# Third layer of a four-layer graph network: the last row tile of both node norms made by VectorE, the order of the stage searched anew

## The chip, the cores and the metric

The kernel runs on one core of a Trainium2 chip. The metric is the device time of one execution in microseconds. One execution was also taken by the hardware profiler; its views give the start and length of every instruction on the engines TensorE (PE, its weight loads PEld), VectorE (DVE), ScalarE (ACT), GpSimd (POOL) and SyncE (SP), and what each waited for.

## The reference

Node rows x (100000 x 128) pass through four graph layers; each layer's input is a row norm. The third layer, cut to what matters:

```
h = relu(layernorm(x))                              # input of the layer
h = layernorm(h) * g1 + b1;  skip = h
ft = h @ W_attn;  e = sum(ft[src] * ft[dst]) per head
p = relu(h @ W_pool + b_pool);  pm = segment_max(p[src], dst)
gate_feat = h @ W_gself + pm @ W_gneigh + b_gate
h2 = elu(softmax-weighted sum of ft[src]) * gate @ W_hr + b_hr + skip
h2 = layernorm(h2) * g2 + b2
x = x + elu(h2 @ W_si + b_si) + h2
h = relu(layernorm(x))                              # input of the fourth layer
```

Only the 25000 edges' end nodes have a sum over edges. For every other node that sum is empty, so its h2 is bias and skip alone, and it can be computed without any edge.

## The kernel before

Tiles are 128 rows by 128 features of float32. Nodes come in blocks of 1024 rows, eight tiles (W = 8) of 128 rows; edges in groups of 512, four tiles (EW = 4). There are 49 edge groups. The stage that is changed is the first pass of the third layer, with names beginning with `l_` and `l2n_`. It handles in 49 lane turns one edge group and one node block each. Four lanes (U = 4) hold separate buffers.

Each engine has its own instruction queue and runs it in order. A helper, `pipeline`, writes these queues: a step is a function of the turn number n, and the table `AT` gives each step a number a.f. On the engine that owns the step, turn h runs all the engine's steps in the order of the fractions f, and each for item h - a. So `PM=2.013` says that in turn h VectorE does PM of item h-2, right after INDEX (0.000) of item h. The numbers set only the order within an engine; engines meet through semaphores. Below, "O_X3(h-3)" names a step with its item. The loop's body holds four turns.

Edge steps, in the order in which one item goes through them: INDEX (VectorE copies the row numbers), GATHER and GATHER2 (GpSimd issues four indirect DMAs each, 64 KB, into `l_xin`), TURN (TensorE transposes the eight tiles), GAIN (ScalarE, PSUM to `l_hT`, line 1987), FEAT (two products, lines 2026 and 2027), FS (ScalarE copies to `l_fs`, line 1995), PSUM (the pool product), POOL (ScalarE, `l_pool`, line 2001), PM (VectorE, a scan for the segment maximum, line 2067), PROD (VectorE, line 2057), EGSUM (TensorE, three products), EG (ScalarE). LOAD, STH, STF and STEG are their DMAs on SP's queue. TURN waits for the gathers; INDEX(n) waits only for the gathers of n-4.

Node steps, class `NodeOuts`, called here with `roots_on_act=True`, `x2_on_dve=True`, `product=False`: O_LOADN and O_LOADX load n2 and x2; O_GAIN and O_H2 (VectorE) form u; O_STATSH (VectorE) takes its statistics; O_GUESSH (ScalarE, three small instructions) and O_REFINEH (VectorE, three small ones) form the inverse root and the bias; O_NORMH (ScalarE, line 1029) writes nh = u * rstd + bias with one instruction for each of the eight tiles; O_TURNH (TensorE) transposes nh; O_YT (ScalarE); O_Z and O_Y (TensorE); O_EXPZ (ScalarE, into u); O_ELU (VectorE, line 1161); O_X3 (VectorE, two instructions, lines 1171 and 1177, the second adds x2 in SBUF); O_STATS3, O_GUESS3, O_REFINE3 and O_NORM3 do the same norm for x3 into n3; O_STO and O_ST3 store x3 and n3. nh, n3 and w have two buffers each, n2, u, x2 and x3 four.

Readers of a norm call `wait_rows`. The second layer uses the same class with `roots_on_act=False`; there GpSimd makes the root and the last tile of each norm and signals `last_ready`.

Order before, on the engines that the text speaks of:

```
VectorE: INDEX(h) PM(h-2) PROD(h-2) STATS3(h-3) REFINE3(h-4) REFINEH(h-1) ELU(h-2) GAIN(h) H2(h) X3(h-2) STATSH(h)
ScalarE: EXPZ(h-2) GAIN(h-1) NORMH(h-1) GUESS3(h-3) FS(h-1) EG(h-2) YT(h-1) POOL(h-2) NORM3(h-4) GUESSH(h)
TensorE: Y(h-3) EGSUM(h-3) FEAT(h-2) TURNH(h-2) PSUM(h-2) Z(h-2) TURN(h-1)
GpSimd:  GATHER(h-1) GATHER2(h-1)
SP:      LOADX(h) STF(h-2) STEG(h-4) LOADN(h) STH(h-4) STO(h-5) ST3(h-5) LOAD(h)
```

Of the kernel before, what the change touches and what calls it, by code (L numbers as in the profile page):

```python
# [21 lines left out]
W = 8  # L22
H = 4
EW = 4
EG = EW * P
U = 4
# [6 lines left out]
ALU = mybir.AluOpType  # L33
# [7 lines left out]
class Chain:  # L41
# [11 lines left out]
    def wait(self, n=None):  # L53

        self.eng.wait_ge(self.sem, self.before + (n or self.n))
# [79 lines left out]
def bass_gnn(nc, a, out):  # L135
# [33 lines left out]
    with ExitStack() as top:  # L169
# [358 lines left out]
        SUM, DIF, M2, NMEAN, VAR, EPS2, RSTD, NB = range(8)  # L528
# [395 lines left out]
        class NodeOuts:  # L924
# [7 lines left out]
            def __init__(self, name, phase, ctx, first, count, banks, gain_on_pool, n2_depth=4,  # L932
                         roots_on_act=False, x2_on_dve=False, product=True):
                def sem(n):
                    return phase.semaphore(f"{name}_{n}")

                def ring(n, depth, shape=(P, W, C)):
                    return [sb(f"{name}_{n}{k}", list(shape), F32, ctx) for k in range(depth)]

                self.first, self.count, self.gain_on_pool = first, count, gain_on_pool  # L940
                self.bh, self.by, self.b3 = banks
                self.tiles = W if roots_on_act else W - 1
                self.n2_depth, self.roots_on_act, self.x2_on_dve = n2_depth, roots_on_act, x2_on_dve
                self.sum_link, self.product = sem("sum_link"), product
                self.guessed, self.newton_link = ([sem(f"{n}{k}") for k in range(2)] for n in ("guessed", "newton_link"))
                self.n2, self.x2, self.u, self.x3 = ring("n2", n2_depth), ring("x2", 4), ring("u", 4), ring("x3", 4)
                self.nh, self.hTh, self.w = ring("nh", 2), ring("hTh", 2), ring("w", 2)
                self.n3, self.hT3 = ring("n3", 2), ring("hT3", 1 if product else 0)
                self.st = [ring(f"st{k}_", U, (P, W // 2, 6)) for k in range(2)]
                self.small = [ring(f"small{k}_", U, (P, 8, W)) for k in range(2)]  # L950
                self.var_ready, self.rstd_ready, self.rows_ready, self.last_ready, self.root_link, self.stats_link = (
                    [sem(f"{n}{k}") for k in range(2)]
                    for n in ("var_ready", "rstd_ready", "rows_ready", "last_ready", "root_link", "stats_link"))
                self.passed = sem("passed")
                (self.gain_ready, self.h2_ready, self.th_ready, self.yT_ready, self.z_ready, self.y_ready, self.exp_ready,
                 self.w_ready, self.x3_ready, self.t3_ready, self.hT3_ready, self.mm3_ready, self.out_ready) = (
                    sem(n) for n in ("gain_ready", "h2_ready", "th_ready", "yT_ready", "z_ready", "y_ready",
                                     "exp_ready", "w_ready", "x3_ready", "t3_ready", "hT3_ready", "mm3_ready",
                                     "out_ready"))
                self.n_loaded, self.x_loaded, self.n3_stored, self.out_stored = (  # L960
                    [sem(f"{n}{h}") for h in range(U)] for n in ("n_loaded", "x_loaded", "n3_stored", "out_stored"))
# [9 lines left out]

            def wait_rows(self, eng, k, value):
                wait(eng, self.rows_ready[k], value)
                if not self.roots_on_act:
                    wait(eng, self.last_ready[k], value)

            def rows_free(self, eng, i, h, k):
                at = i * U + h + 1
# [161 lines left out]
            def vector(self, v):  # L1140
                def stats(i, h, k, src, ready):
                    at = i * U + h + 1
                    st, sm = self.st[k][h], self.small[k][h]
                    v.wait_ge(ready, at)
                    self.wait_rows(v, k, at - U)
                    ch = Chain(v, self.stats_link[k], 1, at)
                    ch.link(pair_stats(v, st, src[h], W))
                    if not self.roots_on_act:
                        negative_mean(v, sm, st, W)
                    variance(v, sm, st, W).then_inc(self.var_ready[k], 1)  # L1150

                def form_h2(i, h):
                    v.wait_ge(self.gain_ready, i * U + h + 1)
                    v.tensor_tensor(self.u[h][:, :, :], self.u[h][:, :, :], wide(hrrows), ALU.add
                                    ).then_inc(self.h2_ready, 1)

                def elu(i, h):
                    at = i * U + h + 1
                    v.wait_ge(self.exp_ready, at)
                    wait(v, self.x3_ready, at - 2)  # L1160
                    v.scalar_tensor_tensor(out=flat(self.w[h % 2]), in0=flat(self.u[h]), scalar=1.0,
                                           in1=bk(self.bh, 2), op0=ALU.min, op1=ALU.max).then_inc(self.w_ready, 1)

                def form_x3(i, h):
                    at = i * U + h + 1
                    v.wait_ge(self.y_ready, at)
                    v.wait_ge(self.w_ready, at)
                    wait(v, *ring_at(self.out_stored, i, h, 4))
                    if not self.product:
                        self.wait_rows(v, 1, at - U)  # L1170
                    v.scalar_tensor_tensor(out=flat(self.x3[h]), in0=bk(self.by, 2), scalar=-1.0,
                                           in1=flat(self.w[h % 2]), op0=ALU.add, op1=ALU.add
                                           ).then_inc(self.sum_link if self.x2_on_dve else self.x3_ready, 1)
                    if self.x2_on_dve:
                        v.wait_ge(self.sum_link, at)
                        v.wait_ge(self.x_loaded[h], 16 * (i + 1))
                        v.tensor_tensor(flat(self.x3[h]), flat(self.x3[h]), flat(self.x2[h]), ALU.add
                                        ).then_inc(self.x3_ready, 1)

                def form_out(i, h):  # L1180
                    at = i * U + h + 1
                    v.wait_ge(self.mm3_ready, at)

                    self.wait_rows(v, 1, at)
                    v.scalar_tensor_tensor(out=flat(self.x3[h]), in0=bk(self.b3, 2), scalar=0.0, in1=flat(self.x3[h]),
                                           op0=ALU.max, op1=ALU.add).then_inc(self.out_ready, 1)

                steps = {"O_H2": form_h2, "O_STATSH": lambda i, h: stats(i, h, 0, self.u, self.h2_ready), "O_ELU": elu,
                         "O_X3": form_x3, "O_STATS3": lambda i, h: stats(i, h, 1, self.x3, self.x3_ready)}
                if self.product:  # L1190
                    steps["O_OUT"] = form_out
                if not self.gain_on_pool:
                    steps["O_GAIN"] = self.gain(v)
                if self.roots_on_act:
                    for k, n in ((0, "O_REFINEH"), (1, "O_REFINE3")):
                        steps[n] = lambda i, h, k=k: refine_root(
                            v, self.newton_link[k], i * U + h + 1, self.small[k][h], self.st[k][h], self.guessed[k],
                            self.rstd_ready[k])
                return steps

        with Phase(nc) as phase, ExitStack() as ctx:
# [478 lines left out]
        with Phase(nc) as phase, ExitStack() as ctx:  # L1680
# [6 lines left out]
            def sems(name):  # L1687
# [35 lines left out]
                      O_H2=0.000, O_STATSH=0.098, O_ROOTH=1.117, O_NORMH=0.752, O_TURNH=1.478, O_YT=1.286, O_Z=1.754,  # L1723
                      O_Y=1.804, O_EXPZ=1.920, O_ELU=2.047, O_X3=2.155, O_STATS3=2.161, O_ROOT3=3.590, O_NORM3=3.157,
# [169 lines left out]
        with Phase(nc) as phase, ExitStack() as ctx:  # L1894
# [29 lines left out]
            def second_bank(h):  # L1924
# [1 line left out]

            block = ctx.enter_context(nc.Block())

            AT = dict(INDEX=0.000, GATHER=1.395, GATHER2=1.946, LOAD=0.597, TURN=1.677, GAIN=1.368, STH=4.263, FEAT=2.166,
                      FS=1.588, STF=2.023, PROD=2.146, PSUM=2.274, POOL=1.915, PM=2.013, EGSUM=3.142, EG=2.715,  # L1930
                      STEG=4.138, O_LOADN=0.178, O_LOADX=0.000, O_GAIN=0.587, O_H2=0.666, O_STATSH=0.970, O_NORMH=1.458,
                      O_TURNH=2.272, O_YT=1.905, O_Z=2.436, O_Y=3.000, O_EXPZ=2.032, O_ELU=2.420, O_X3=2.847,
                      O_STATS3=3.251, O_NORM3=4.920, O_ST3=5.351, O_STO=5.275, O_GUESSH=0.979, O_REFINEH=1.312,
                      O_GUESS3=3.538, O_REFINE3=4.287)

            @block.sync
            def _(sp):
# [577 lines left out]
```

## Time and profile before

| | |
|---|---|
| runs shown, us | 3908.74, 3929.48, 3928.48; median 3928.48 |
| the profiled execution, us | 3932.53 |
| its span in the profile, us | 3930.8 |
| mean granted TensorE clock | 0.882 |
| busy over the span | PE 72%, DVE 79%, ACT 67%, POOL 63% |
| the stage that is changed | 2202 to 2900 us |

Busy shares over the whole span mix many stages, so they say little about this one; the views of a window do. In the rows below, times are microseconds from the start of the span unless marked ns. "x8" is a count of instructions merged into one row, and what stands in brackets is how long the engine sat idle before the row and what released it.

### The profile page before, as it was taken

Reading aid. Unit: us, or ns where it says so; the run is one execution under the profiler, and the core shown is the slowest. Engines: PE = TensorE matmul, PEld = TensorE weight load, DVE = VectorE, ACT = ScalarE, POOL = GpSimd, SP = SyncE. Lnnn points to the kernel's source line nnn. Section 1 sums busy time; section 2 is a strip of 40 time slices with the busy share of each in tenths; the row PEclk is TensorE's granted clock in tenths of the full one; section 3 lists DMA queues with packets and bytes.
Section 4 is the critical chain, followed back from the end, with each engine's and each line's share of the span. In section 5 each row is a group of like instructions: output and inputs, shape, how many; then the busy total and the mean of one; then the engine's idle time right before and its main releaser. Section 6 shows DMA issues by size and latency. Waiting matters only on the chain. (4 is left out here: it accounts for less than half of the span.)

```text
span 3930.8 us, 60955 instructions
## 1 busy us (share of the span) xinstructions
PE 2835.4 (72%) x15479; PEld 1909.1 (49%) x15479; DVE 3107.7 (79%) x7196; ACT 2649.5 (67%) x6247; POOL 2490.2 (63%) x2371
## 2 busy tenths in 40 slices
PE   3777774577888488888888688888838998878200
PEld 2444442355666366555556444444415776766200
DVE  5999996789999699999999589888867886777200
ACT  3989985477888678787787489888855776222000
POOL 4777772577777566666665567666603444777576
PEclk9999997688887799999999799999968999999655
DMA  3777775699887456565565478777746776999311
GB/s 119 258 243 251 246 242 171 197 268 269 287 284 254 158 184 203 188 197 188 197 195 185 163 245 261 260 245 248 251 143 226 262 260 214 390 394 395 128 44 41
DMA packets 396793, 880.16 MB, mean 224 GB/s; under 512 B 97063, under 2 KB 101784, under 8 KB 396640
## 3 DMA queue, kind: packets, MB, share of 16 engines
q1 hardware_dynamic: 336072, 787.90, 58.0%
q0 software_dynamic: 56448, 88.63, 8.9%
q10 hardware_dynamic: 4152, 2.28, 0.3%
q8 instruction: 44, 0.72, 0.1%
q14 instruction: 77, 0.63, 0.0%
HBM read 499.81 MB, written 381.94 MB: 224 GB/s over the span
## 5 line engine op out<-in xcount | busy, mean ns | idle before, releaser
L647 POOL DMA_INDIRECT l_xin<-t_n,l_index x392 | 451.2, 1151 | 230.7 <-issue 133.9
L647 POOL DMA_INDIRECT l_xin<-in_x_dram,l_index x392 | 446.8, 1140 | 167.3 <-issue 107.9
L647 POOL DMA_INDIRECT l_xin<-t_x,l_index x196 | 212.8, 1086 | 184.0 <-DVE l_index L636 137.7
L1611 POOL DMA_INDIRECT row_map<-edge_row,scat_i x196 | 208.4, 1063 | 161.4 <-POOLq L81 93.9
L2383 POOL DMA_INDIRECT l_xin<-t_n,maps_i x196 | 230.0, 1173 | 88.7 <-issue 48.9
L594 POOL TENSOR_TENSOR l2b_small<-l2b_small,half 128x4 f32<-128x4 f32 x98 | 98.5, 1005 | 291.7 <-DVE l2b_small L582 291.7
L1616 POOL DMA_INDIRECT maps_i<-row_map,ends_i x196 | 218.2, 1113 | 70.8 <-issue 65.2
L2392 POOL DMA_INDIRECT out_dram<-l_res,scat_i x196 | 192.9, 984 | 84.7 <-issue 62.1
L2410 ACT ACTIVATE l_nT<-ps 128x1024 f32<-128x1024 f32 x49 | 50.2, 1024 | 235.9 <-PE ps L2437 235.9
L594 POOL TENSOR_TENSOR l1n_small<-l1n_small,half 128x8 f32<-128x8 f32 x98 | 173.1, 1766 | 28.4 <-DVE l1n_small L582 27.1
L812 ACT ACTIVATE l0n_n<-l0n_u,l0n_small 128x128 f32<-128x128 f32 x392 | 156.0, 480 | 31.8 <-DVE l0n_small L716 31.5
L812 ACT ACTIVATE l0m_n<-l0m_x,l0m_small 128x128 f32<-128x128 f32 x392 | 156.1, 480 | 28.5 <-DVE l0m_small L716 28.1
L1083 POOL TENSOR_TENSOR l1n_u<-l1n_n,g1rows 128x1024 f32<-128x1024 f32 x49 | 115.3, 2352 | 74.3 <-DMA l1n_n<-t_n 74.3
L812 ACT ACTIVATE l0n_n<-l0n_x,l0n_small 128x128 f32<-128x128 f32 x392 | 155.5, 481 | 4.1 <-DVE l0n_small L716 4.1
L566 DVE BATCH_NORM_STATS2 l0m_st<-l0m_x 128x6 f32<-128x256 f32 x392 | 139.6, 418 | 23.0 <-DMA l0m_x<-in_x_dram 22.3
L1029 ACT ACTIVATE l2n_nh<-l2n_u,l2n_small 128x128 f32<-128x128 f32 x392 | 155.6, 483 | 0.0
L812 ACT ACTIVATE l0m_n<-l0m_u,l0m_small 128x128 f32<-128x128 f32 x392 | 155.4, 482 | 0.0
L1029 ACT ACTIVATE l2n_n<-l2n_x,l2n_small 128x128 f32<-128x128 f32 x392 | 155.3, 477 | 0.0
L1029 ACT ACTIVATE l1n_nh<-l1n_u,l1n_small 128x128 f32<-128x128 f32 x343 | 137.1, 481 | 15.8 <-POOL l1n_small L600 15.8
L566 DVE BATCH_NORM_STATS2 l0n_st<-l0n_x 128x6 f32<-128x256 f32 x392 | 139.3, 418 | 3.6 <-DMA l0n_x<-in_x_dram 3.4
L870 PEld LDWEIGHTS ps<-wres,l0m_hT 128*128 128x128 f32 x784 | 126.6, 253 | 29.0 <-issue 29.0
L870 PE MATMUL ps<-wres,l0m_hT 128*128 128x128 f32 x784 | 137.7, 347 | 0.0
(394 smaller groups left out, 9681.8 us busy)
## 6 DMA issues: line engine op xcount, KB each, us to landing
l0n_x<-in_x_dram SPq DMA_DIRECT2D x49, 512.0 KB, 5.2
hd_e<-l_hT SPq DMA_DIRECT2D x98, 256.0 KB, 4.8
t_x<-l0n_x SPq DMA_DIRECT2D x49, 512.0 KB
t_n<-l0n_n SPq DMA_DIRECT2D x49, 512.0 KB
l0m_x<-in_x_dram SPq DMA_DIRECT2D x49, 512.0 KB, 7.7
t_x<-l0m_x SPq DMA_DIRECT2D x49, 512.0 KB
t_n<-l0m_n SPq DMA_DIRECT2D x49, 512.0 KB
l1n_n<-t_n SPq DMA_DIRECT2D x49, 512.0 KB
```

Of the source, the lines that this page charges most:

```text
L566: ins = v.bn_stats(st[:, k, :], src[:, 2 * k:2 * k + 2, :].rearrange("p t c -> p c t"))
L594: g.tensor_tensor(sm[:, RSTD, t], sm[:, VAR, t], half[:, t], ALU.pow).then_inc(link, 1)
L647: g.indirect_dma_start(out=dst[:, w, :], out_offset=None, in_=table, in_offset=bass.IndirectOffsetOnAxis(ap=index[:, w:w + 1], axis=0), bo ...
L812: ins = act.activation(dst[h % 2][:, t, :], src[h][:, t, :], ACT.Identity, scale=sm[:, RSTD, t:t + 1], bias=sm[:, NB, t:t + 1])
L870: ins = pe.matmul(btile(t // 4, t % 4), self.hT0[0][:, t, :], wres0[:, :], start=False, stop=t % 4 == 3 and not self.sum_on_pe)
L1029: ins = act.activation(dst[h % 2][:, t, :], src[h][:, t, :], ACT.Identity, scale=sm[:, RSTD, t:t + 1], bias=sm[:, NB, t:t + 1])
L1083: eng.tensor_tensor(self.u[h][:, :, :], self.n2[h % self.n2_depth][:, :, :], wide(g1rows), ALU.mult).then_inc(self.gain_ready, 1)
L1611: g.indirect_dma_start(out=row_map, out_offset=bass.IndirectOffsetOnAxis(ap=scat_i[:, t:t + 1], axis=0), in_=edge_row[:, t:t + 1], in_offs ...
L1616: g.indirect_dma_start(out=smap_i[:, t:t + 1], out_offset=None, in_=row_map, in_offset=bass.IndirectOffsetOnAxis(ap=src_i[:, t:t + 1], axi ...
L2383: g.indirect_dma_start(out=xin[k % U][:, w, :], out_offset=None, in_=t_n3, in_offset=bass.IndirectOffsetOnAxis(ap=smap_i[:, t:t + 1], axis=0),
L2392: g.indirect_dma_start(out=out, out_offset=bass.IndirectOffsetOnAxis(ap=scat_i[:, t:t + 1], axis=0), in_=res[:, k, w * C:(w + 1) * C], in_ ...
L2410: act.activation(flat(nT[0]), node_banks(h), ACT.Relu).then_inc(nT_ready, 1)
```

## The change

In this stage ScalarE makes seven of the eight tiles of each norm, and VectorE makes the eighth in two new steps, O_LASTH and O_LAST3. Each waits for the root of its item, which VectorE itself finished, and for the buffer to be free. `wait_rows` now always waits for `last_ready` too. The numbers of the stage's `AT` are all new.

```
-                self.tiles = W if roots_on_act else W - 1
+                self.tiles = W - 1
...
                 wait(eng, self.rows_ready[k], value)
-                if not self.roots_on_act:
-                    wait(eng, self.last_ready[k], value)
+                wait(eng, self.last_ready[k], value)
...
+                    def last_rows(i, h, k, dst, src):
+                        sm = self.small[k][h]
+                        v.wait_ge(self.rstd_ready[k], i * U + h + 1)
+                        self.rows_free(v, i, h, k)
+                        v.tensor_scalar(dst[h % 2][:, W - 1, :], src[h][:, W - 1, :], sm[:, RSTD, W - 1:W],
+                                        sm[:, NB, W - 1:W], ALU.mult, ALU.add).then_inc(self.last_ready[k], 1)
+
+                    steps["O_LASTH"] = lambda i, h: last_rows(i, h, 0, self.nh, self.u)
+                    steps["O_LAST3"] = lambda i, h: last_rows(i, h, 1, self.n3, self.x3)
...
-            AT = dict(INDEX=0.000, GATHER=1.395, GATHER2=1.946, LOAD=0.597, TURN=1.677, GAIN=1.368, STH=4.263, FEAT=2.166,
-                      FS=1.588, STF=2.023, PROD=2.146, PSUM=2.274, POOL=1.915, PM=2.013, EGSUM=3.142, EG=2.715,
-                      STEG=4.138, O_LOADN=0.178, O_LOADX=0.000, O_GAIN=0.587, O_H2=0.666, O_STATSH=0.970, O_NORMH=1.458,
-                      O_TURNH=2.272, O_YT=1.905, O_Z=2.436, O_Y=3.000, O_EXPZ=2.032, O_ELU=2.420, O_X3=2.847,
-                      O_STATS3=3.251, O_NORM3=4.920, O_ST3=5.351, O_STO=5.275, O_GUESSH=0.979, O_REFINEH=1.312,
-                      O_GUESS3=3.538, O_REFINE3=4.287)
+            AT = dict(INDEX=0.000, GATHER=2.732, GATHER2=3.388, LOAD=2.150, TURN=2.313, GAIN=1.304, STH=2.940, FEAT=2.556,
+                      FS=1.748, STF=3.602, PROD=2.471, PSUM=2.852, POOL=2.235, PM=2.450, EGSUM=3.363, EG=2.694,
+                      STEG=4.559, O_LOADN=0.000, O_LOADX=0.848, O_GAIN=0.000, O_H2=0.057, O_STATSH=0.742, O_NORMH=1.371,
+                      O_TURNH=2.598, O_YT=1.925, O_Z=3.180, O_Y=3.230, O_EXPZ=2.285, O_ELU=2.578, O_X3=3.019,
+                      O_STATS3=3.463, O_NORM3=4.238, O_ST3=6.556, O_STO=5.223, O_GUESSH=0.504, O_REFINEH=1.051,
+                      O_GUESS3=3.301, O_REFINE3=3.752, O_LASTH=1.946, O_LAST3=4.898)
```

The order that follows from the new numbers:

```
VectorE: INDEX(h) GAIN(h) X3(h-3) REFINEH(h-1) H2(h) PM(h-2) STATS3(h-3) PROD(h-2) ELU(h-2) STATSH(h) REFINE3(h-3) LAST3(h-4) LASTH(h-1)
ScalarE: POOL(h-2) NORM3(h-4) EXPZ(h-2) GUESS3(h-3) GAIN(h-1) NORMH(h-1) GUESSH(h) EG(h-2) FS(h-1) YT(h-1)
TensorE: Z(h-3) Y(h-3) TURN(h-2) EGSUM(h-3) FEAT(h-2) TURNH(h-2) PSUM(h-2)
GpSimd:  GATHER2(h-3) GATHER(h-2)
SP:      LOADN(h) LOAD(h-2) STO(h-5) ST3(h-6) STEG(h-4) STF(h-3) LOADX(h) STH(h-2)
```

## Rows read from the trace of the kernel before

**Rows 1.** Timeline of VectorE: index copies of turn 3 and turn 48.
```profile
2236.07 0.17 DVE L640 COPY l_index<-maps_i 128x8 int32<-128x8 int32 x1
...
2851.19 0.17 DVE L640 COPY l_index<-maps_i 128x8 int32<-128x8 int32 x1
```

**Rows 2.** Windows view; start:end, us, busy per engine, granted clock, DMA share, GB/s.
```profile
2236.00:2851.00 615.00, 516.84 (x2421) 285.15 (x2421) 528.34 (x1077) 533.47 (x1243) 416.37 (x360) 0.96 0.76 248
```

**Rows 3.** Groups, 2250 to 2850: shapes xcount | busy us, mean ns | idle before.
```profile
L647 POOL DMA_INDIRECT l_xin<-t_n,l_index x352 | 405.6, 1152 | 193.0 <-issue 119.0 <-DVE l_index L640 73.9
L1029 ACT ACTIVATE l2n_nh<-l2n_u,l2n_small 128x128 f32<-128x128 f32 x352 | 139.7, 483 | 0.0
```

**Rows 4.** Waits, 2250 to 2850: who waited <- for whom: us, times, longest.
```profile
POOL l_xin L647 <- DVE l_index L640: 73.9, 26, 5.7
PE ps L2021 <- DMA l_xin<-t_n,l_index: 61.0, 18, 5.0
...
DVE l_pm L2067 <- ACT l_pool L2001: 50.7, 17, 4.4
...
ACT l_hT L1987 <- PE ps L2021: 42.4, 17, 5.1
...
DVE l2n_x L1171 <- PE ps L1120: 11.6, 9, 2.5
...
DVE l2n_w L1161 <- ACT l2n_u L1044: 3.8, 17, 0.3
```

**Rows 5.** Timeline of VectorE: the PM scans that waited.
```profile
2522.65 1.28 DVE L2067 TENSOR_TENSOR_SCAN l_pm<-l_neg,l_pm,l_pool 128x512 f32<-128x512 f32 x1 [4.09 <-ACT l_pool L2001]
...
2563.34 1.28 DVE L2067 TENSOR_TENSOR_SCAN l_pm<-l_neg,l_pm,l_pool 128x512 f32<-128x512 f32 x1 [4.29 <-ACT l_pool L2001]
```

**Rows 6.** Timeline of all engines: first and last gather, transpose, pool copy, gather.
```profile
2494.49 1.31 POOL L647 DMA_INDIRECT l_xin<-t_n,l_index  x1 [3.95 <-DVE l_index L640]
...
2505.31 1.00 POOL L647 DMA_INDIRECT l_xin<-t_n,l_index  x1 [0.31 <-issue]
...
2511.30 1.09 PE L2021 MATMUL ps<-ident,l_xin 128*128 128x128 f32 x8 [3.79 <-DMA l_xin<-t_n,l_index]
...
2521.68 0.66 ACT L2001 ACTIVATE l_pool<-ps,cols 128x512 f32<-128x512 f32 x1
...
2535.74 1.42 POOL L647 DMA_INDIRECT l_xin<-t_n,l_index  x1 [5.26 <-DVE l_index L640]
```

**Rows 7.** Timeline of VectorE: steps of a turn without a wait.
```profile
2534.76 0.17 DVE L640 COPY l_index<-maps_i 128x8 int32 x1
2535.07 1.28 DVE L2067 TENSOR_TENSOR_SCAN l_pm<-l_neg,l_pm,l_pool 128x512 f32<-128x512 f32 x1
2536.28 0.67 DVE L2057 TENSOR_TENSOR l_prod<-ps,l_fs 128x512 f32<-128x512 f32 x1
...
2540.49 1.22 DVE L1083 TENSOR_TENSOR l2n_u<-l2n_n,g1rows 128x1024 f32<-128x1024 f32 x1
...
2544.14 1.23 DVE L1177 TENSOR_TENSOR l2n_x<-l2n_x 128x1024 f32<-128x1024 f32 x1
...
2546.85 0.17 DVE L640 COPY l_index<-maps_i 128x8 int32 x1
```

**Rows 8.** Timeline of TensorE: EGSUM after a long wait; EGSUM and FEAT without one.
```profile
2513.83 1.89 PE L2036 MATMUL ps<-l_prod,heads 128*16 128x512 f32 x2
...
2526.09 1.03 PE L2036 MATMUL ps<-l_prod,heads 128*16 128x512 f32 x2
...
2528.77 1.12 PE L2026 MATMUL ps<-l_hT,wattn 128*128 128x512 f32 x2
```

**Rows 9.** Groups of VectorE over the whole span, by shape: two 128x128 instructions.
```profile
L1668 DVE SCALAR_TENSOR_TENSOR l0b_xe<-ps,l0b_factor,l0b_xe 128x128 f32<-128x128 f32 x196 | 55.2, 344 | 3.6
...
L515 DVE TENSOR_SCALAR whr<-whr 128x128 f32<-128x128 f32 x1 | 0.2, 218 | 0.0
```

**Rows 10.** Timeline of GpSimd: a gather inside a VectorE add.
```profile
2544.19 2.04 POOL L647 DMA_INDIRECT l_xin<-t_n,l_index  x1 [0.30 <-issue]
```

## The prediction

> **What bounds the kernel now.** I first found the edited stage in the timeline: it runs from 2202 to 2900 us of a 3930.8 us span, in 49 lane turns. From the index copy of turn 3 to that of turn 48 pass 2851.19 - 2236.07 = 615.12 us, 45 turns of 13.67 us [rows 1]. The windows view over these 615 us shows no engine full: VectorE is busy 528.3 us (11.7 a turn), ScalarE 533.5 (11.9), TensorE 516.8 (11.5), at a granted clock of 0.96, GpSimd 416.4, DMA 0.76 [rows 2]. GpSimd's real need is larger: each gather takes 1.152 us on average [rows 3] and 0.30 us lie before the next [rows 6], so eight take 8 x 1.45 = 11.6 us; 352 gathers also waited 73.9 us for VectorE's index copy [rows 3]. So four engines need about 11.5 to 12 us and the turn takes 13.67.
>
> The view of waits over 600 us (43.9 turns) says what ends last: VectorE 50.7 us in front of PM for ScalarE's pool copy (17 waits), 11.6 and 3.8 us elsewhere; TensorE 61.0 us for gathered rows (18 waits); ScalarE 42.4 us for the transpose of them (17) [rows 4]. The equal counts are one stall seen by three engines. Without it VectorE would need (600 - 66.1)/43.9 = 12.16 us a turn.
>
> The timeline shows the rhythm: PM starts at 2522.65 (after 4.09 us of waiting), at 2535.07, right behind the index copy of 2546.85, and at 2563.34 (after 4.29) [rows 5, 7]. Two turns of about 12.1 us, then one of 16.3: three take 40.69. That is a closed loop over three turns. Order on VectorE before: INDEX(h), PM(h-2), ..., so INDEX(n) stands nearly a whole turn behind PM(n-3). Its legs: PM(n-3) to INDEX(n), 2546.85 - 2535.07 = 11.8; INDEX to first gather, 2535.74 - 2534.76 = 0.98; first to last of eight gathers, some 10.8 (2494.49 to 2505.31 here, seven steps of 1.45 give 10.2); last gather to the transpose that waited for it, 2511.30 - 2505.31 = 6.0; transpose to PM, 2522.65 - 2511.30 = 11.35, through hT, O_Y, EGSUM, FEAT, FS, PSUM and the pool copy at 2521.68 [rows 5 to 7]. Sum 40.9 against 40.7 measured. This loop, not an engine, sets 13.6 us.
>
> **The change, part by part.** (1) ScalarE loses two of sixteen norm tiles. A tile of nh costs 139.7/352 = 0.397 us of its time, one of n3 the same [rows 3]; it saves 0.79 us a turn, 11.9 to about 11.1. Nothing waits on ScalarE's total, so alone this is worth nothing.
>
> (2) VectorE gains two TENSOR_SCALARs of 128x128, LASTH and LAST3. The trace has no such instruction with per-partition scalars. Nearest from below: 218 ns, the same shape from SBUF with a constant; from above: 344 ns, a 128x128 with a PSUM source and a second tensor [rows 9]. I take 0.22 (one source, in SBUF); nothing hides it once VectorE is the bound. 12.16 + 2 x 0.22 = 12.60 us a turn; with 0.344, 12.85. No gain is possible from it, as it is added work. Their waits (own REFINE a half turn or more earlier, nh read two turns before, the n3 store) are long met: LAST3 stands in DVE turn n+4, and ST3 moves from SP turn n+5 to n+6.
>
> (3) The order. On VectorE it is now INDEX(h), GAIN(h), X3(h-3), REFINEH(h-1), H2(h), PM(h-2), STATS3(h-3), PROD(h-2), ELU(h-2), STATSH(h), REFINE3(h-3), LAST3(h-4), LASTH(h-1). With step lengths of the free turn [rows 7] these begin at 0, 0.2, 1.4, 3.8, 4.3, 5.5, 6.7, 8.3, 8.9, 10.1, 11.6, 12.1, 12.35. So INDEX(n) now follows PM(n-3) by 12.6 - 5.5 = 7.1 us, not 11.8. Transpose to PM: TensorE has TURN, EGSUM, FEAT, TURNH, PSUM in one piece. From the first pair of EGSUM to the first of FEAT pass 2528.77 - 2526.09 = 2.7 us; FEAT has two pairs of 1.1, PSUM one, and a set of eight transposes takes 1.1 [rows 6, 8]; with steps 0.1 closer than they last, as they overlap, TURN 0.9, EGSUM 2.7, FEAT 2.0, TURNH 1.0, PSUM 1.1, and 1.0 from the pool copy's start to PM's [rows 5, 6] with its wait: 8.9. ScalarE beside it has GAIN 1.2, seven tiles of NORMH 2.8, GUESSH, EG and FS some 2 by the same timeline, not later. With 0.6 for the hand-overs about 9.5 us, where 11.35 stood. The loop is 7.1 + 1.0 + 10.8 + 6.0 + 9.5 = 34.4, or 11.5 us a turn: below 12.60. GATHER and GATHER2 carry new numbers, but GpSimd has only these two and their sequence is the same.
>
> (4) What is next. I laid the other engines against VectorE's turn (12.6 us). PROD(h-2) ends at 9.0 and lets EGSUM start; FEAT ends at 13.75, TURNH(h-1) at 14.75 (LASTH(h-1) is there at 12.6), YT 14.85 to 16.1, pool copy 16.9, where PM wants it at 18.1; Z ends at 18.5, Y at 19.5, X3 wants it at 26.6; TURN(h) could start at 19.5, and up to 20.7 without harm, since EGSUM(h-1) waits for PROD until 21.6; EXPZ ends at about 20.3, ELU wants it at 21.5. ScalarE: GUESS3(h-3) starts at 8.4, after STATS3, and its turn has 1 us to spare. TensorE waits about 1.3 us a turn ahead of EGSUM. So every other path has 1 to 3 us, and VectorE is the bound.
>
> Behind SP's waits: ST3(h-6) now waits for LAST3(h-6), and LOADX(h), STH(h-2) and the next LOADN stand behind it; it is passed by about phase 12.6, and the loads are needed 15 us or more later. It gathers LOADN, LOAD, STO, ST3, STEG and STF (2.1 MB) into 3 us near the last gather. Before, 6.0 us from last gather to transpose came with 1.6 MB just issued; say 7.0 now.
>
> Gathers: one that starts inside a VectorE add of two SBUF tensors ends late: started at 2544.19, with the add at 2544.14 to 2545.37, it took 2.04 us, where one that is not held takes 1.00 [rows 6, 7, 10]. The new turn has such adds at 0.2, 2.65 and 4.3, just where the group begins: gathers start at 0.98 (held to 1.4), 2.7 (held to 3.9), 5.2 (held to 5.6), then every 1.3, the last at 12.1, and the next group could start at 13.4 = turn + 0.8. So GpSimd needs 12.42 us, under 12.60 by a hair; rows land at 12.1 + 7 = 19.1, before 20.7. The rule for this stands in the Trainium skill, "SBUF — State Buffer", section "SBUF: two separate sides": a VectorE instruction with two SBUF inputs, or in a mode with both ports, holds a port pair that GpSimd needs. By that rule the adds' hold is as the trace shows, and the two new one-source instructions would hold GpSimd too, up to 2 x 0.22 us: it would need 12.86 us a turn and become the bound. No row here shows that half.
>
> (5) Sum. I take 12.60 + 0.15 = 12.75 us a turn; the 0.15 is for jitter, half of the 0.24 to 0.38 us that free turns before lose now and then. 45 x (13.67 - 12.75) = 41.4. PM(0) still waits for the first gathers, but INDEX(3) follows it sooner, by some 3.5 us as 7.1 stands for 10.7. The drain (2851 to 2900) loses ScalarE tiles and gains a lane of X3 depth: 0 +/- 3, taken as +2 lost. Saved: about 43 us. The profiled execution took 3932.5 us (1.7 around its span), 4.0 over the median 3928.5. 3932.5 - 43 = 3889.5; less the 4.0, 3886.
>
> **Rivals.** A, the above: loop gone, VectorE the bound. Turn 12.45 (new tiles at 0.14, no jitter) to 12.95 (0.344 and 0.1): saving 32 to 58, so 3870 to 3896. Chance 0.62.
>
> B, GpSimd becomes the bound: held gathers push a group past VectorE's turn. Deciding point: more than 12.6 us for eight gathers; they need 8 x 1.30 = 10.4, and three adds and the two new instructions can hold them up to 3 x 1.05 + 0.44. For: such rows recur in most turns. Against: the holds computed above come to 2.0. At 12.9 to 13.3 us a turn it saves 17 to 35 with fewer other losses: 3896 to 3914. Chance 0.17.
>
> C, no change: rows land so late that the loop still closes at 41. Without the landing leg its sum is 28.4, so landing would have to grow from 6.0 to 12.6 us. For: the burst, and a shorter turn moves the same bytes at about 270 GB/s rather than 248. Or another stall on TURNH, YT, Z and EXPZ takes back what the loop gives. 3914 to 3945. Chance 0.13.
>
> D, slower: the clock. After long waits TensorE's matmuls took twice the time (EGSUM's first pair 1.89 us at 2513.83, after the wait at 2511.30, against 1.03 at 2526.09) [rows 6, 8]. If the new 1.3 us wait ahead of EGSUM, every turn, brought the lower level, the path PROD to ELU, 11.9 us with 1.3 us to spare, would grow by the 5 us of EGSUM, FEAT and TURNH, and the turn to about 16. It decides from 0.4 of the turns: 12.75 + 0.4 x 3.3 = 14.1, that is +20 us, 3948 and more. Against: free turns wait 0.8 us at full clock. Chance 0.08.
>
> **Numbers.** Half a per cent (19.6 us) is about what can be told from no change here. Faster than 3909: A and most of B, 0.75; within: the rest of B and most of C, 0.17; slower: D, 0.08. The range leaves out 0.05 below and 0.15 above: 3870 to 3918.
>
> **What would show it.** PM's starts evenly spaced near 12.7, not 12-12-16. The waits of VectorE for the pool copy and of TensorE for gathered rows near nothing; instead TensorE waits ahead of EGSUM for PROD or PM. VectorE busy over 95% of the steady part, ScalarE's nh and n groups 343 each at 0.40. GpSimd's wait for the index copy short (under 1 us). Wrong if the new tiles cost over 0.35, if gathers average over 1.3 us and POOL never waits for INDEX (B), if TensorE still waits for rows (C), or if the clock in 2236 to 2850 is below 0.9 (D).

## The result, and the profile after

| | median us | runs | against the kernel before |
|---|---|---|---|
| before, six runs beside it | 3913.57 | 3905.21 to 3929.48 | |
| changed | 3855.78 | 3851.99 to 3870.82 | 0.985, 95% interval 0.9831 to 0.9868 |
| its profiled execution | 3861.28 | span 3859.5 | 71.3 below that of before |

The change saves 58 us, 1.5%. The forecast was a saving of 43 us and a time of 3886, with a lower end of 3870; the measured median lies below it. One later execution, of the kernel "changed, INDEX back", took 4904.8 us at a granted clock of 0.55 and is left out of its row below. The profiled execution of before lay 19 us above its median and that of the changed kernel 5.5 above, so the two profiles differ by 71 us where the medians differ by 58.

The stage lasts from 2202.07 to 2832.79 us, 630.7 us where it took 697.6. The granted clock below is the share of full speed at which TensorE was allowed to run. The windows view from the index copy of turn 3 to that of turn 48 (start:end, us, busy per engine, granted clock, DMA share, GB/s), as [rows 2]:

```profile
2232.00:2787.00 555.00, 496.22 (x2434) 274.05 (x2434) 541.85 (x1172) 514.75 (x1168) 379.98 (x363) 1.00 0.81 277
```

45 turns now take 554.9 us, 12.33 each, and VectorE is busy 541.85/555 = 97.6% of it. The timeline of VectorE, one turn and the start of the next, answers to [rows 5, 7]:

```profile
2552.26 0.16 DVE L640 COPY l_index<-maps_i 128x8 int32 x1
2552.33 1.22 DVE L1082 TENSOR_TENSOR l2n_u<-l2n_n,g1rows 128x1024 f32<-128x1024 f32 x1
2553.47 1.22 DVE L1170 SCALAR_TENSOR_TENSOR l2n_x<-ps,l2n_w 128x1024 f32<-128x1024 f32 x1
...
2557.53 1.28 DVE L2076 TENSOR_TENSOR_SCAN l_pm<-l_neg,l_pm,l_pool 128x512 f32<-128x512 f32 x1
...
2563.99 0.35 DVE L1203 TENSOR_SCALAR l2n_n<-l2n_x,l2n_small 128x128 f32<-128x128 f32 x1
2564.25 0.34 DVE L1203 TENSOR_SCALAR l2n_nh<-l2n_u,l2n_small 128x128 f32<-128x128 f32 x1
2564.51 0.17 DVE L640 COPY l_index<-maps_i 128x8 int32 x1
```

No row carries a wait. Index copies follow each other at 12.25, 12.26, 12.46 and 12.48 us, where before there was a rhythm of about 12, 12 and 16 in most of the stage. Each new tile lasts 0.34 us and moves the next instruction by 0.26.

The view of waits, 2240 to 2780 us (us in total, times, longest), as [rows 4]:

```profile
POOL l_xin L647 <- DVE l_index L640: 61.0, 33, 2.0
...
PE ps L2045 <- DVE l_prod L2066: 48.0, 41, 1.5
...
ACT l2n_small L701 <- DVE l2n_small L582: 27.6, 41, 1.0
...
PE ps L2030 <- DMA l_xin<-t_n,l_index: 1.7, 2, 1.5
```

The other compute engines wait for VectorE now: TensorE 1.2 us a turn ahead of EGSUM for PROD, ScalarE 0.7 ahead of GUESS3 for STATS3, GpSimd 61.0/33 = 1.85 us a time for the index copy. VectorE itself has no row here. The wait for gathered rows went from 61.0 to 1.7 us, PM's for the pool copy from 50.7 to nothing.

Where the 71.3 us of the two profiled executions lie: from each stage's first index copy to that of turn 3 4.0 us, 45 turns x (13.67 - 12.33) = 60.2, from the copy of turn 48 to the next stage 48.7 - 46.0 = 2.7, and some 4.4 outside the stage, where both kernels do the same work.

### The profile page after: what moved, and what is told of

Same layout as the page of the kernel before. It is cut to its first block and busy times, and to the rows that moved or that the text cites. A ratio compares the mean times of both kernels' runs of the same rounds, so it can differ in the third digit from the quotient of the medians.

```text
span 3859.5 us, 61134 instructions
## 1 busy us (share of the span) xinstructions
PE 2820.0 (73%) x15479; PEld 1905.5 (49%) x15479; DVE 3127.7 (81%) x7294; ACT 2624.9 (68%) x6149; POOL 2448.9 (63%) x2371
## 5 line engine op out<-in xcount | busy, mean ns | idle before, releaser
L647 POOL DMA_INDIRECT l_xin<-t_n,l_index x392 | 410.9, 1048 | 205.1 <-issue 122.5
L1028 ACT ACTIVATE l2n_n<-l2n_x,l2n_small 128x128 f32<-128x128 f32 x343 | 136.8, 482 | 0.6 <-DVE l2n_small L716 0.6
L1315 PE MATMUL ps<-ident,l_cen 128*128 128x128 f32 x392 | 68.7, 332 | 93.3 <-DVE l_cen L1349 93.3
```

Of the source, the lines that this page charges most:

```text
L647: g.indirect_dma_start(out=dst[:, w, :], out_offset=None, in_=table, in_offset=bass.IndirectOffsetOnAxis(ap=index[:, w:w + 1], axis=0), bo ...
L1028: ins = act.activation(dst[h % 2][:, t, :], src[h][:, t, :], ACT.Identity, scale=sm[:, RSTD, t:t + 1], bias=sm[:, NB, t:t + 1])
L1315: ins = pe.transpose(btile(2 + w // EW, w % EW), cen[h][:, w, :], ident[:, :])
```

## The experiments

All times are medians; the ratio is to runs of the kernel before on the same chip. "Turn" is the mean distance of PM's starts from item 3 to item 47, read from the timeline of the one profiled execution of each kernel.

| kernel | median us | ratio, 95% interval | turn us |
|---|---|---|---|
| before | 3913 to 3929 by chip | 1 | 13.63 |
| changed | 3855.8 | 0.985, 0.9831 to 0.9868 | 12.31 |
| order alone | 3856.2 | 0.9849, 0.9828 to 0.9869 | 12.34 |
| tiles alone | 3929.4 | 1.0044, 1.0027 to 1.0061 | 14.05 |
| INDEX alone moved | 3844.5 | 0.9819, 0.9798 to 0.984 | 12.07 |
| changed, INDEX back | 3880.2 | 0.9925, 0.9902 to 0.9948 | 12.91 |
| changed, constants | 3852.9 | 0.98, 0.9771 to 0.9829 | 12.14 |
| INDEX moved by one step | 3871.6 | 0.9857, 0.9832 to 0.9882 | 12.40 |
| INDEX moved, and tiles | 3879.1 | 0.9876, 0.985 to 0.9902 | 12.70 |
| before, transposes added | 3923.5 | 1.0002, 0.9984 to 1.0019 | 13.55 |
| changed, again | 3854.7 | 0.9832, 0.9814 to 0.9849 | 12.30 |
| INDEX alone, again | 3856.1 | 0.9832, 0.9815 to 0.9848 | 12.07 |

**The order alone.** Edit: the kernel before with the new numbers and without the two steps.

```
-            AT = dict(INDEX=0.000, GATHER=1.395, ...
+            AT = dict(INDEX=0.000, GATHER=2.732, ...
```

> The new order alone: ScalarE makes all eight tiles of both norms again, VectorE has no LASTH and LAST3. Theory L (a loop of three turns, PM to INDEX to gathers to transpose to PM, set the old time, and the order opened it): the stage's turn falls from 13.67 us to the next bound, ScalarE's 12.1 to 12.3 us, so 60 to 70 us below the kernel before, and within 8 us of the changed kernel on either side; VectorE's own need would be 12.33 - 2 x 0.26 = 11.8 us. Theory S (ScalarE's relief of 0.79 us a turn is what paid): the turn stays at 13.2 us or more, 20 us or less gained.

Measured: 0.9849, a turn of 12.34 us. The order gives the whole gain; moving two tiles from ScalarE to VectorE adds none. The turn is just above the 12.1 to 12.3 us expected for ScalarE's bound: from 2250 to 2750 us ScalarE is busy 488.4 of 500 us, and VectorE waits 13.0 us for EXPZ.

**The tiles alone.** Edit: the changed kernel with the old numbers for all old steps; LASTH stands behind REFINEH, LAST3 behind REFINE3.

```
+                      O_LASTH=1.313, O_LAST3=4.314)
```

> The tiles moved, the old order kept (LASTH behind REFINEH, LAST3 behind REFINE3). Theory L: the loop still binds, and one of its three turns' worth of VectorE lies in its leg from PM to INDEX, so its 0.52 us come in once per three turns: turn 13.67 + 0.17 = 13.8 us, some 8 us slower than before, with PM still waiting for the pool copy. Theory S: faster by 10 us or more. A third view, each instruction of VectorE adds to the turn: 0.52 x 45 = 23 us slower.

Measured: 1.0044, 17 us slower, between the 8 and the 23 us of the two views. The rhythm of the loop is still there, in the timeline of VectorE:

```profile
2502.01 1.28 DVE L2077 TENSOR_TENSOR_SCAN l_pm<-l_neg,l_pm,l_pool 128x512 f32<-128x512 f32 x1
...
2520.09 1.28 DVE L2077 TENSOR_TENSOR_SCAN l_pm<-l_neg,l_pm,l_pool 128x512 f32<-128x512 f32 x1 [4.09 <-ACT l_pool L2011]
...
2532.75 1.28 DVE L2077 TENSOR_TENSOR_SCAN l_pm<-l_neg,l_pm,l_pool 128x512 f32<-128x512 f32 x1
```

The change's named part is a small loss by itself. The turn rose by 0.42 us, where the theory of the loop allowed 0.17. The legs of the loop (they are listed for other kernels further down) say where: against before, PM to INDEX grew by 0.32 us and the way from the first to the last gather by 0.82, to 11.04, as 35 gathers of the 500 us from 2250 on started 0.15 to 0.25 us into GAIN's add and took 1.84 to 1.94 us.

**INDEX alone moved.** Edit: the kernel before with one VectorE instruction a nearly full turn earlier against all others, whose order stays (every other number is one higher).

```
-            AT = dict(INDEX=0.000, GATHER=1.395, ..., PM=2.013, ...
+            AT = dict(INDEX=0.200, GATHER=2.395, ..., PM=3.013, ...
```

> The kernel before with one step moved: VectorE copies the row numbers right behind PM(n-3) and PROD(n-3), in place of a turn later (INDEX 0.200 and all other steps one turn later, their order untouched). Theory L: the leg from PM to INDEX falls from 11.8 to 2 us, the loop to 31 us or 10.3 a turn, so the turn goes to the bound of ScalarE and VectorE, 12.15 to 12.4 us: 55 to 68 us faster, from this one step. If the new order pays by something else (fewer gathers held by VectorE's adds, the shorter path from the transpose to PM): 15 us or less.

Measured: 0.9819, 71 us faster, a little more than the 55 to 68 expected, a turn of 12.07 us, clock 1.00. The windows view of this kernel, 500 us of the stage:

```profile
2250.00:2750.00 500.00, 456.18 (x2241) 248.73 (x2240) 483.02 (x994) 493.11 (x1159) 392.35 (x336) 1.00 0.87 285
```

ScalarE is busy 98.6%. Its gathers are held by VectorE's adds as often as before (1168 ns each, against 1152), so fewer holds are not the cause of the gain. One copy's place is.

**The changed kernel with INDEX back.** Edit: `INDEX=0.449` for `INDEX=0.000`, right before PM.

> The changed kernel with INDEX put back to the place right before PM(h-2) (0.449 for 0.000), so that a full turn lies between PM(n-3) and INDEX(n). Theory L: the loop is 12.3 + 1.0 + 9.7 + 6 + 9.5 = 38.5 us, 12.8 a turn: 20 us slower than the changed kernel, some 38 us faster than before, PM waiting for the pool copy in one turn of three. If INDEX's place doesn't matter: as the changed kernel, 58 us faster than before.

Measured: 0.9925, 29 us faster than before (34 by the medians), where some 38 was expected, and a turn of 12.91 where 12.8 was expected. The rows of its waits, 2250 to 2750:

```profile
POOL l_xin L647 <- DVE l_index L640: 55.5, 34, 2.8
PE ps L2030 <- DMA l_xin<-t_n,l_index: 53.9, 36, 2.7
...
ACT l_hT L1996 <- PE ps L2030: 42.9, 36, 3.0
```

The wait for gathered rows is back, in nearly every turn and not in one of three. PM waits for the pool copy 12 times in these 500 us, 9.1 us in total.

**Constants in the new steps.** Edit:

```
-  v.tensor_scalar(dst[...], src[...], sm[:, RSTD, W - 1:W], sm[:, NB, W - 1:W], ALU.mult, ALU.add)
+  v.tensor_scalar(dst[...], src[...], 1.0, 0.0, ALU.mult, ALU.add)
```

> The changed kernel, LASTH and LAST3 scaling by the constants 1 and 0 in place of the root and bias of each row (this leaves the norm of the last tile out). If reading the per-row scalars is what makes the instruction last 345 ns: it falls to the 218 ns of the one constant case in the trace, the distance to the next from 0.26 to 0.14 us, the turn from 12.33 to 12.1 us and the time by some 11 us against the changed kernel. If the length comes from the shape or from sharing with GpSimd: 345 ns and the changed kernel's time.

Measured: the turn falls from 12.31 to 12.14, 7.6 us over 45 turns, where 11 was expected. Groups on the tile nh (duration in ns, min/median/max), this kernel:

```profile
L1203 DVE TENSOR_SCALAR l2n_nh<-l2n_u x49: 214/220/223, 2219.2 to 2804.9; 128x128 f32<-128x128 f32 x49
```

and the changed kernel:

```profile
L1203 DVE TENSOR_SCALAR l2n_nh<-l2n_u,l2n_small x49: 336/341/560, 2215.8 to 2808.4; 128x128 f32<-128x128 f32 x49
```

Reading two scalars per row costs 0.12 us an instruction. The ratios, on different chips, lie 0.005 apart; the turn is the better measure.

**INDEX moved by one step only.** Edit: the kernel with INDEX alone moved, with `INDEX=0.969`, right before STATSH.

> As the kernel with the one step moved, but INDEX stands right before STATSH (0.969) in place of behind PROD (0.200). The leg from PM(n-3) to INDEX(n) is then 10.2 us in place of 11.8 (before) or 1.8. Theory L: loop 40.9 - 1.6 = 39.3 us, 13.1 us a turn, some 25 us faster than before; the one with INDEX behind PROD was 69 faster. If any earlier place serves: as that one.

Measured: 0.9857, and a turn of 12.40, not 13.1. It is 56 us faster than before, where 25 was expected: 1.6 us off one leg was forecast to shorten the loop by as much, and the loop lost 3.7. Why is told below.

**INDEX moved, and the tiles.** Edit: the same with `INDEX=0.200` and the two new steps, O_LASTH=2.313, O_LAST3=5.314.

> The kernel with the one step moved and both tiles given to VectorE as well. There VectorE needs 11.95 us of a turn of 12.07. Theory: VectorE sets the turn and each tile costs its 0.26 us: 12.47 us, 18 us slower than with INDEX moved alone, some 51 us faster than before. If ScalarE's relief were worth anything there: not slower than with INDEX moved alone (69 us faster than before).

Measured: 0.9876, 49 us faster than before; the turn went from 12.07 to 12.70, where 12.47 was expected. Two tiles cost 0.63 us a turn in the kernel that has no loop to hide them: 2 x 0.26, and LASTH starts 0.20 us after the last REFINE step (2509.47 to 2509.67), where another step would have started after 0.09. ScalarE's relief is worth nothing there.

**Work added to TensorE.** Edit, in TURN of the kernel before, with the two other waits moved ahead of it:

```
+  for w in range(2 * EW):
+      pe.transpose(btile(4 + 2 * (h % 2) + w // EW, w % EW), ident[:, :], ident[:, :])
   pe.wait_ge(gathered[h], 16 * 2 * EW * (i + 1))
```

> The kernel before, old order, with work added: ahead of its wait for gathered rows TensorE transposes the identity eight times into the bank that it will fill anyway (about 1 us a turn; no output changes). Theory L with the clock: the long waits of 3.8 to 4.7 us after which EGSUM's first pair took 1.89 in place of 1.03 us become 2.8 us and shorter, the clock stays at the upper level, the loop loses the 1.7 us by which TensorE's steps were slower (6.2 against 4.5 us from TURN to FEAT), so 39.0 us or 13.0 a turn: some 27 us faster than before, though work was added. If the clock plays no part: the turn 13.63 or up to 1 us more, 0 to 45 us slower.

Measured: 1.0002, and a turn of 13.55, so over the whole stage the forecast of 13.0 failed. The clock still fell after most of the waits for rows, though they had become shorter (3.3 us at most): TURN to FEAT took 4.95 us on average against 5.07 before, and about 6.2 in most of the stalled turns. It shows that 1 us of TensorE work a turn was free.

In one stretch the condition did come about. The windows view of this kernel, that stretch and a later one:

```profile
2418.00:2574.00 156.00, 140.91 (x744) 83.14 (x743) 139.73 (x280) 144.13 (x333) 116.88 (x95) 1.00 0.80 261
2603.00:2838.00 235.00, 208.04 (x1055) 124.60 (x1053) 202.69 (x418) 206.53 (x481) 157.91 (x137) 0.96 0.78 253
```

Items 14 to 27 all have 4.5 to 4.6 us from TURN to FEAT, and PM's starts there lie 13.09 us apart, close to the 13.0 forecast for a clock that stays up. From item 28 to 46 they lie 13.84 apart. In the kernel before, items 14 to 27 have three turns with 6.2 us from TURN to FEAT and lie 13.39 apart. These are stretches picked from traces, so they support the clock's part and don't prove it.

**Both once more, on one chip.**

> The changed kernel once more, on the chip of the next one: 1.5% below the kernel before.

> INDEX alone moved, once more: its turn of 12.07 against 12.31 us gives 44 x 0.24 = 11 us below the changed kernel, 1.8% below the kernel before.

Measured: 0.9832 both, and not the 11 us between them that were expected. The turns are 12.30 and 12.07 again, and the stage is 631.5 against 624.0 us, but the executions can't be told apart (3854.7 and 3856.1 us). That INDEX alone is better than the change is shown for the stage, not for the kernel.

## Why the prediction was right and where it was wrong

The mechanism was right, the sum of part (5) was not, and the median came out below the range. Its step that failed is VectorE's own time in a turn: 12.16 us was carried over from the old order, where the new order needs 11.81, and 0.15 of jitter was put on top. The second step is the level of 3928.5 us from which the saving was taken. Both are worked out below.

**Right: the loop.** The legs, averaged from the timelines over items 5 to 46, in us:

```
                     PM->INDEX ->gather 1 ->gather 8 ->TURN ->FEAT ->FS  ->pool ->PM   three turns
before                   12.28     1.01      10.22    6.73   5.07  2.52   2.14  1.00      41.0
changed                   7.03     1.01       9.59    8.31   4.88  2.26   1.80  2.13      37.0
INDEX alone moved         1.78     3.26      10.44   10.00   4.52  2.86   2.13  1.25      36.2
INDEX by one step        10.37     1.17       9.94    5.50   4.53  2.59   2.14  0.99      37.2
changed, INDEX back      12.49     0.97      10.18    5.92   3.88  2.41   1.83  1.01      38.7
```

The legs lead from PM of one item to PM of the item three later, so they add up to three turns whether the loop binds or not. Whether it binds shows in the waits. The leg from PM to INDEX is 7.03 us after the change; 7.1 was forecast. Where the loop does not bind, slack shows as a longer time from gather 8 to TURN (8.3 and 10.0 against 5.5 to 6.0 where TensorE waits for the rows). From TURN to PM 9.5 us was forecast for the new order; with INDEX back, where the loop binds, it took 3.88 + 2.41 + 1.83 + 1.01 = 9.13, and gather 8 to TURN took 5.92, near the 6.0 of the sum and not the 7.0 feared in part (4). That the loop, and in it INDEX's place, made the old time is shown from both sides: one instruction moved gives all of the gain, and put back it takes about half of it.

**Right: what is next.** VectorE is the bound; TensorE waits 1.2 us for PROD (1.3 forecast), ScalarE, which was to have 1 us a turn to spare, 0.7 for STATS3, and moving tiles off ScalarE is worth nothing by itself.

**Wrong: the size of a turn, part (5).** 12.75 was forecast, 12.33 came: 45 x 0.42 = 19 us. Term by term, first the jitter of 0.15 (-6.8 us). It was counted twice. PM's starts lie 12.25 us apart three times and 12.68 the fourth, all through the middle of the stage. The fourth is where the loop's body of four turns starts anew; the timeline of VectorE at turn 32:

```profile
2588.77 0.34 DVE L1203 TENSOR_SCALAR l2n_nh<-l2n_u,l2n_small 128x128 f32<-128x128 f32 x1
2589.22 0.17 DVE L640 COPY l_index<-maps_i 128x8 int32 x1
```

The copy starts 0.45 us after the tile's start, where it is 0.26 elsewhere. The kernel before loses such time too (0.43 us ahead of its index copy at 2518.39), so the average of 12.16 held it already. Second, VectorE's own need without tiles (-15.8 us): it is 12.33 - 0.52 = 11.81, not 12.16; this is worked out, as no run has the new order without tiles and VectorE as its bound. The kernel with INDEX alone moved keeps the old order of all other steps and runs at 12.07, so 12.16 was at least 0.09 too high for the old order as well. The rest is that the new order has fewer instructions right behind their own producer. GAIN is followed after 1.14 us by X3 [2552.33 to 2553.47], where H2, which reads its result, came after 1.26 (2540.49 to 2541.75 before), and the index copy is followed after 0.07 us, where PM came after 0.20 to 0.31 [rows 7]. Third, the tile costs 0.26, not 0.22 (+3.6 us); the row of the constant case [rows 9] lacked the two scalars per row, and the duration of 344 ns taken as upper end was met.

**Wrong: the drain.** 2 us lost was forecast, 2.7 gained.

**Wrong: the level.** The forecast was tied to a median of three, 3928.5. With six runs it is 3913.6, and by chip it was 3913 to 3929. 15 of the 30 us by which 3886 missed are this, and that is chance and no mechanism. The other 15 lie in the saving, 43 forecast and 58 measured. The terms above come to more, as they are read from the profiled executions, 71.3 us apart; what was longer than usual in the profiled execution of before is not shown.

**Wrong: rival D's price and the loop's own sum.** I summed the loop with the stalled turn's 11.35 us from TURN to PM and took it for the path's length. It holds TensorE at the lower of its two clock levels in part (granted clock 0.95 from 2600 to 2850 us, with such turns, and 1.00 from 2404 to 2470 us, without). Timeline of TensorE in the kernel before, after a wait of 2.19 us and after one of 1.92:

```profile
2431.78 1.06 PE L2021 MATMUL ps<-ident,l_xin 128*128 128x128 f32 x8 [2.19 <-DMA l_xin<-t_n,l_index]
2433.65 1.03 PE L2036 MATMUL ps<-l_prod,heads 128*16 128x512 f32 x2
2436.32 1.13 PE L2026 MATMUL ps<-l_hT,wattn 128*128 128x512 f32 x2
...
2470.36 1.09 PE L2021 MATMUL ps<-ident,l_xin 128*128 128x128 f32 x8 [1.92 <-DMA l_xin<-t_n,l_index]
...
2472.93 1.89 PE L2036 MATMUL ps<-l_prod,heads 128*16 128x512 f32 x2
```

From TURN to FEAT 4.5 us in the first; 6.2 us in the second, and 2511.30 to 2517.51, 6.2 us again, after the wait of 3.79 [rows 6, 8]. So the length of the one wait doesn't decide. D had priced the lower level at 5 us for EGSUM, FEAT and TURNH; from TURN to FEAT it cost 1.7 here. Items 14 to 18 of that trace all took 4.5 to 4.6, and their loops 38.5 to 39.9 us, while most others took 41 to 41.8. So the stall lengthened itself: of the some 2 us more in a loop 1.7 are TensorE's, when one of the three turns took the whole wait. Against 39.3 the kernel with INDEX moved by one step fits: 39.3 - 1.6 = 37.7, or 12.6 a turn, and 12.40 came, at a clock of 1.00 and with every TURN to FEAT at 4.5. This is read from traces. The kernel with transposes added held the clock up in one stretch only, and there its turn was 13.09; so the share of the clock is supported, and not shown by a run of its own.

**Rivals.** B did not come, and GpSimd's need was overrated: 12.42 us a turn was forecast, with a wait for the index copy under 1 us. It took 1045 ns a gather and still waited 61.0 us in 540, 1.4 a turn, so it needed about 10.9. I had placed the second gather just inside the add at 2.65; it started at 2542.41, before the add at 2542.50, and took 0.99. The half of the port rule that the forecast could not see, that an instruction in a mode with both ports holds GpSimd too (Trainium skill, "SBUF — State Buffer", "SBUF: two separate sides"), cost nothing here. In the changed kernel the new steps stand where GpSimd mostly waits for INDEX. In the kernel with the tiles alone 35 gathers started 0.24 to 0.33 us into a tile of 0.34 and took 1.00, the free length. In the kernel with INDEX moved and the tiles others started 0.17 to 0.28 into one and took 1.00 to 1.04, and with INDEX back one started 0.15 in and took 0.99. Of starts within the first 0.02 us there are only a few (2374.24 there, 2218.22 with the tiles alone, both 1.00). So no run here shows a tile that held a gather by more than 0.04 us. C and D did not come: the granted clock rose to 1.00.

## What to carry to other kernels

When no engine is full and waits of several engines have the same count, look for a loop that goes through more than one turn: measure its legs from one item's rows, divide by the turns that it spans, and look for a cheap instruction queued behind a late one. Here that was a copy of 0.17 us that only releases the gathers. The time of one round says nothing by itself, as it is always the number of turns times the turn: look for the waits, and move the suspected instruction alone. An order found by search may hold one move that matters; take it alone and see what the rest is worth. Measure the legs of a loop in turns that did not stall, as a stall also lengthens what follows it.

## What the runs showed of the hardware

A 128x128 float32 TENSOR_SCALAR on VectorE took 0.34 us with two scalars per row and 0.22 with constants, and a turn with two of them was 0.17 us shorter with constants (12.14 against 12.31). The length of a single wait of TensorE didn't tell whether matmuls at half speed followed (1.89 against 1.03 us for a pair of 512 columns): after 1.92 and 3.79 us they did (before, 2470.36 and 2511.30), after 2.19 (before, 2431.78) and 2.98 (transposes added, 2549.48) they did not. A gather that started 0.05 us into an add of two SBUF tensors took 2.04 us in place of 1.00; those that started 0.02 to 0.33 us into a 128x128 TENSOR_SCALAR took 0.99 to 1.04.
